# Layer 0's entry: one weight per step, means on ScalarE, squares and dense chunks at other steps, loads in another order

## The diff under test

The weights are made one per step: products 2 to 7 in steps 0 to 5, their additions in steps 1 to 6, in three banks in place of four. VectorE does the sum of tile k first in its step, the negative mean moves to ScalarE, and the multiplication by ln_g follows the writing of tile k-2. The squares go to steps 4, 6, 8 and 10, chunks to steps 7, 9, 11, 12, 13, 15, 17 and 18; the two dummy matmuls of steps 4 and 5 are gone, and six instead of four stand before the first product. The row constants are loaded in two parts, the first 3 of 7 vectors early, and the two dense units come ahead of x's third and fourth quarter. TensorE waits for the small constants in step 3 and no longer before step 0.

```diff
-WARM_UP = 4
+WARM_UP = 6
-        ROW_STEPS = (3, 1)
+        ROW_STEPS = (2, 1)
-        SQUARE_AT = 6
-        CHUNK_STEP = (7, 9, 11, 13, 15, 16, 17, 18)
-        WEFF_BANK = (3, 4, 5, 7)
+        CHUNK_STEP = (7, 9, 11, 12, 13, 15, 17, 18)
+        SQUARE_STEP = (4, 6, 8, 10)
+        WEFF_BANK = (3, 4, 7)
+        FIRST_ROWS = 3 * D
@@ sync (loads)
-            sp.dma_start(row[:, :], rows).then_inc(s_rows, 16)
+            sp.dma_start(row[:, 0:FIRST_ROWS], rows[:, 0:FIRST_ROWS]).then_inc(s_rows, 16)
...
             load_x_rows(1)
+            for s in range(2):
+                sp.dma_start(units[:, 8 + s, :], units0[s]).then_inc(s_dense0, 16)
+            sp.dma_start(row[:, FIRST_ROWS:], rows[:, FIRST_ROWS:]).then_inc(s_more_rows, 16)
             for g in range(2, NGROUPS):
                 load_x_cols(g)
                 load_x_rows(g)
-            for s in range(6):
-                sp.dma_start(units[:, 8 + s, :], units0[s]).then_inc(s_dense0 if s < 2 else s_units0, 16)
+            for s in range(2, 6):
+                sp.dma_start(units[:, 8 + s, :], units0[s]).then_inc(s_units0, 16)
@@ scalar, entry
+                    if l == 0 and st.k - 1 in SQUARE_STEP:
+                        ... (copy of the square, now first in the step)
-                        act.wait_ge(y.stat, t * ROW_STEPS[l] + (2, 1)[l])
+                        act.wait_ge(y.stat, t * ROW_STEPS[l] + 1)
+                        if l == 0:
+                            nc.scalar.activation(neg_mean[:, s:s + 1], row_sum[:, s:s + 1], ACT.Copy, scale=-1.0 / D).then_inc(y.mean, 1)
+                            act.wait_ge(y.mean, t + 1)
@@ vector, prepare
-                for b in range(B):
-                    V.tensor_scalar(bsw[:, b, :], bsT, c2[:, b:b + 1], None, ALU.mult).then_inc(s_bsw, 1)
-                for b in range(2):
-                    add_base(b)
+                for b in range(4):
+                    scale_lora(b)
+                add_base(0)
+                scale_lora(4)
+                scale_lora(5)
+                add_base(1)
+                scale_lora(6)
+                scale_lora(7)
@@ vector, entry
-                    if l == 0 and 1 <= st.k < B // 2:
-                        add_base(2 * st.k)
-                        add_base(2 * st.k + 1)
+                    if l == 0 and st.has(0):
+                        ...
+                        stat.did(V.scalar_tensor_tensor(c_row[:, s, :], ps[t % 3][:, 0:D], 1.0, r("b_base"),
+                                                         ALU.mult, ALU.add, accum_out=row_sum[:, s:s + 1]))
                     if st.has(q + 2):
...
                     if st.has(q):
                         if l == 0:
-                            stat.then(... the sum, as above ...)
-                            stat.then(V.tensor_scalar(neg_mean[:, s:s + 1], row_sum[:, s:s + 1], -1.0 / D, None, ALU.mult))
+                            dve.wait_ge(y.mean, t + 1)
                             stat.did(V.scalar_tensor_tensor(g_row[:, s, :], c_row[:, s, :], neg_mean[:, s:s + 1], r("ln_g"),
                                                             ALU.add, ALU.mult))
+                    if l == 0 and 1 <= st.k < B - 1:
+                        add_base(st.k + 1)
@@ tensor, entry
+                    if l == 0 and st.k < B - 2:
+                        lora_product(st.k + 2)
+                    if l == 0 and st.k in SQUARE_STEP:
+                        g = SQUARE_STEP.index(st.k)
...
-                    elif l == 0 and 4 <= st.k < CHUNK_STEP[0]:
-                        if st.k == 4:
-                            pe.wait_ge(s_weff, B)
-                        keep_awake(1)
-                    if l == 0 and st.k < 3:
-                        for b in range(2 * st.k + 2, 2 * st.k + 4):
-                            lora_product(b)
-            pe.wait_ge(s_small, 32)      # before entry(0); now in step 3
```

More of the change, by code:

```diff
@@ L353, in two_layers @@
         s_qzero = [sem(f"queue_zeroed{l}") for l in range(2)]
-        s_rows = sem("rows_loaded")
+        s_rows = sem("first_rows_loaded")
+        s_more_rows = sem("other_rows_loaded")
         s_xt = [sem(f"x_cols_loaded{i}") for i in range(NGROUPS)]
@@ L398, in two_layers @@
             y.stat = sem(f"row_steps{l}")
+            if l == 0:
+                y.mean = sem("means_made0")
             y.sq = sem(f"squares_summed{l}")
@@ L720, in step @@
                 def step(st):
+                    if l == 0 and st.k - 1 in SQUARE_STEP:
+                        g = SQUARE_STEP.index(st.k - 1)
+                        act.wait_ge(s_prod, g + 1)
+                        nc.scalar.copy(A2_[:, g, :, :].rearrange("p k c -> p (k c)"), ps[5][:, :]).then_inc(s_a2, 1)
                     if st.has(q + 4) and st.tile(q + 4) % GROUP == GROUP - 1:
@@ L766, in step @@
                                              bias=ab1[:, c:c + 1]).then_inc(y.da, 1)
[L767 to L770, removed]
                 if l == 1:
@@ L900, in add_base @@
                 dve.wait_ge(s_weffmm, b + 1)
-                V.tensor_tensor(weff[:, b, :, :].rearrange("p k o -> p (k o)"), ps[WEFF_BANK[b % 4]][:, :], wbaseT, ALU.add).then_inc(s_weff, 1)
+                V.tensor_tensor(weff[:, b, :, :].rearrange("p k o -> p (k o)"), ps[WEFF_BANK[b % 3]][:, :], wbaseT, ALU.add).then_inc(s_weff, 1)
             def prepare():
@@ L912, in prepare, with scale_lora @@
                 dve.wait_ge(s_prep, 4)
-                for b in range(B):
+                def scale_lora(b):
                     V.tensor_scalar(bsw[:, b, :], bsT, c2[:, b:b + 1], None, ALU.mult).then_inc(s_bsw, 1)
-                for b in range(2):
-                    add_base(b)
+                for b in range(4):
[6 more added lines that the diff above has]
+                scale_lora(7)
                 dve.wait_ge(s_rows, 16)
@@ L924, in step @@
                 def step(st):
-                    if l == 0 and 1 <= st.k < B // 2:
-                        add_base(2 * st.k)
-                        add_base(2 * st.k + 1)
+                    if l == 0 and st.has(0):
+                        s, t = st.slot(0), st.tile(0)
+                        stat.start(t)
+                        dve.wait_ge(y.cond_mm, t + 1)
+                        after(dve, y.sq, st, 0, 2)
+                        after(dve, s_res, st, 0, 2)
+                        stat.did(V.scalar_tensor_tensor(c_row[:, s, :], ps[t % 3][:, 0:D], 1.0, r("b_base"),
+                                                         ALU.mult, ALU.add, accum_out=row_sum[:, s:s + 1]))
                     if st.has(q + 2):
@@ L941, in step @@
                         dve.wait_ge(y.lgt, g + 1)
+                        if l == 0 and g == 0:
+                            dve.wait_ge(s_more_rows, 16)
                         lg4 = ps[LOGIT_BANK[l]][:, P:2 * P].rearrange("p (j e) -> p j e", j=GROUP)[:, :, 0:E]
@@ L958, in step @@
                         s, t = st.slot(q), st.tile(q)
-                        stat.start(t)
-                        dve.wait_ge(y.cond_mm, t + 1)
-                        after(dve, y.sq, st, q, 2)
                         after(dve, y.norm, st, q, 2)
                         if l == 0:
-                            after(dve, s_res, st, q, 2)
-                            stat.then(V.scalar_tensor_tensor(c_row[:, s, :], ps[t % 3][:, 0:D], 1.0, r("b_base"),
-                                                             ALU.mult, ALU.add, accum_out=row_sum[:, s:s + 1]))
-                            stat.then(V.tensor_scalar(neg_mean[:, s:s + 1], row_sum[:, s:s + 1], -1.0 / D, None, ALU.mult))
+                            dve.wait_ge(y.mean, t + 1)
                             stat.did(V.scalar_tensor_tensor(g_row[:, s, :], c_row[:, s, :], neg_mean[:, s:s + 1], r("ln_g"),
@@ L970, in step @@
                         else:
+                            stat.start(t)
+                            dve.wait_ge(y.cond_mm, t + 1)
+                            after(dve, y.sq, st, q, 2)
                             stat.did(V.tensor_tensor(c_row[:, s, :], ps[3 + s][:, 0:D], r("bias1"), ALU.add))
-                    if l == 0 and st.k in (SQUARE_AT + 5, SQUARE_AT + 9):
-                        half = (st.k - SQUARE_AT - 5) // 4
+                    if l == 0 and 1 <= st.k < B - 1:
+                        add_base(st.k + 1)
+                    if l == 0 and st.k in (11, 15):
+                        half = (st.k - 11) // 4
                         norms(A2_, half, 4, s_a2, (half + 1) * GENS // 2)
-                    if l == 0 and st.k == SQUARE_AT + 10:
+                    if l == 0 and st.k == 16:
                         largest_norms()
-                    if l == 0 and st.k == SQUARE_AT + 12:
+                    if l == 0 and st.k == 18:
                         largest_of_all()
@@ L1380, in lora_product @@
                 pe.wait_ge(s_bsw, b + 1)
-                if b >= 4:
-                    pe.wait_ge(s_weff, b - 3)
+                if b >= 3:
```

(24 more changed lines are left out.)

## What the kernel has to compute

```python
# conditioning: one effective weight per batch b (8 of them)
out  = einsum('btc,oc->bto', x, W_base) + b_base
lora = einsum('bter,eor,be->bto', einsum('btc,erc->bter', x, As), Bs, w)
c    = out + lora * 2.0
# layer 0 ffn
xn     = layernorm(c) * ln_g + ln_b
abel   = gelu(xn @ aw1 + ab1) @ aw2 + ab2          # dense part, hidden 1024
logits = xn @ gate_w + gate_b                      # 6 experts, top 2
nonabel = moe(xn) @ expm(gens[0]) @ ... @ expm(gens[3])
gate   = sigmoid(concat(abel, nonabel) @ gc_w + gc_b)
x = x + c + abel * (1 - gate) + nonabel * gate
# layer 1: masked mixed weights, RMS-normed experts (14 routed of top 2, 2 shared), added to x
```

## The kernel as it stood

| what | value |
|---|---|
| median of 3 executions | 692.64 us (691.61 to 695.57) |
| profiled execution, own time | 695.27 us |
| its span in the profile | 693.5 us |
| TensorE (PE) busy | 664.8 us, 96% |
| VectorE (DVE) busy | 337.2 us, 49% |
| ScalarE (ACT) busy | 169.4 us, 24% |
| GpSimd (POOL) busy | 180.2 us, 26% |
| chain that ended last | PE 90%, SP's issues 3%, DVE 3%, DMA 2% |

### Its profile

How to read it: one execution, slowest core, us unless ns; L and a number is a source line. 1 busy time by engine, 2 the same in 40 slices (tenths; PEclk the granted TensorE clock), 3 DMA queues, 4 the chain that set the end, 5 groups by cost and what they waited for, 6 DMA issues and landing times.

```text
span 693.5 us, 12856 instructions
## 1 busy us (share of the span) xinstructions
PE 664.8 (96%) x3643; PEld 540.5 (78%) x3644; DVE 337.2 (49%) x908; ACT 169.4 (24%) x377; POOL 180.2 (26%) x239
## 2 busy tenths in 40 slices
PE   8799999989999999999989889989999999999997
PEld 6576678778999999556768647579999999996756
DVE  5655896646544444407477480024444444441063
ACT  1355412212222222031146540201111111111120
POOL 2542377105000000476023307720000000002770
PEclk9999999999999999999999999999999999999999
DMA  8996532472222221379730244221122222221361
GB/s 324 393 388 198 185 129 100 160 274 83 68 68 76 68 68 61 104 213 380 297 122 1 97 208 160 106 76 62 61 76 68 68 76 68 68 68 56 104 188 46
DMA packets 60429, 93.88 MB, mean 135 GB/s; under 512 B 9712, under 2 KB 51568, under 8 KB 57072
## 3 DMA queue, kind: packets, MB, share of 16 engines
q1 hardware_dynamic: 54256, 76.73, 32.0%
q0 software_dynamic: 6144, 16.79, 7.7%
HBM read 59.42 MB, written 34.08 MB: 135 GB/s over the span
## 4 chain that ended last, share of the span: by engine, by line
PE 90%; SPq 3%; DVE 3%; DMA 2%; issue 1%; ACT 1%; DVEq 0%; POOL 0%; ACTq 0%
PE ps L1596 21%; PE ps L1612 21%; PE ps L1652 14%; PE ps L1640 14%; PE ps L1364 5%; PE ps L1520 4%; PE ps L1432 3%; PE ps L1488 2%; PE ps L1503 2%; PE ps L1467 2%; DMA units<-in_units 2%; SPq L504 1%; PE ps L1574 1%; DVE units L1136 1%; DMA z_all<-queue 1%
## 5 line engine op out<-in xcount | busy, mean ns | idle before, releaser
L1596 PEld LDWEIGHTS ps<-ring 128*128 128x128 f32 x1312 | 160.4, 193 | 8.8 <-issue 3.1
L1596 PE MATMUL ps<-ring 128*128 128x128 f32 x1312 | 161.4, 277 | 4.0 <-DVE ring L1229 2.4
L1612 PE MATMUL ps<-units,ring 128*128 x656 | 155.3, 380 | 1.0 <-ACT ring L837 0.5
L1612 PEld LDWEIGHTS ps<-units,ring 128*128 128x128 f32 x656 | 118.3, 190 | 14.7 <-issue 2.0
L697 POOL DMA_INDIRECT z_all<-answer,pos_i x32 | 31.3, 977 | 306.0 <-DMA answer<-ring 296.8
L1652 PE MATMUL ps<-units,ring 128*128 128x256 f32 x448 | 99.6, 384 | 2.2 <-issue 2.2
L1640 PE MATMUL ps<-znt,units 128*128 (+1 forms) x224 | 98.6, 597 | 2.2 <-DVE units L1205 1.0
L1652 PEld LDWEIGHTS ps<-units,ring 128*128 128x128 f32 x448 | 86.2, 193 | 17.6 <-issue 5.9
L1640 PEld LDWEIGHTS ps<-znt,units 128*128 128x128 f32 x224 | 42.6, 192 | 54.2 <-issue 53.2
L672 POOL DMA_INDIRECT queue<-z_all,pos_i x64 | 66.8, 1044 | 60.1 <-DVE table L1083 41.2
L1229 DVE TENSOR_SCALAR ring<-units,col 128x512 f32 x90 | 39.7, 483 | 64.6 <-PE ps L1596 50.7
(11 more groups left out here) (169 smaller groups left out, 653.1 us busy)
## 6 DMA issues: line engine op xcount, KB each, us to landing
units<-in_units SPq DMA_DIRECT2D x24, 1024.0 KB, 12.3
z_all<-queue SPq DMA_DIRECT2D x82, 128.0 KB, 2.0
answer<-ring SPq DMA_DIRECT2D x82, 128.0 KB, 1.7
queue<-units SPq DMA_DIRECT2D x1, 5760.0 KB, 19.9
queue<-ring SPq DMA_DIRECT2D x1, 4736.0 KB, 31.9
units<-in_x_cols SPq DMA_DIRECT2D x4, 512.0 KB, 8.9
res<-in_x_rows SPq DMA_DIRECT2D x4, 512.0 KB, 10.8
units<-in_w1c SPq DMA_DIRECT2D x4, 512.0 KB, 5.3
```

The costliest lines, as they stand in the source:

```text
L1596: i = mm(ps[2 + s][:, c * P:(c + 1) * P], q_w1[:, s, k * HID + c * P:k * HID + (c + 1) * P], q_col[:, s, k, :], start=(k == 0), stop=(k == ...
L1612: i = mm(ps[6 + s][:, 0:D], q_hidc[:, s, c, :], flat[:, bass.ds(at + W2_AT + c * D, D)], start=(c == 0), stop=(c == HC - 1))
```

## A guess before measuring

TensorE was taken to bound the kernel from 31.3 us on, with others holding it up before. The terms 2.3 + 1.8 + 1.5 + 1.5 - 1.5 gave 5.6 us saved, so 687.0 us, range 684.5 to 690.0.

## Timing with the edit

New time over old: 0.9942, so faster.

| | before | changed |
|---|---|---|
| median, 8 executions each, same session | 694.07 us | 689.90 us |
| ratio to before, 95% interval | 1 | 0.9942 (0.9922 to 0.9962) |
| profiled execution, own time | 695.27 us | 691.05 us |
| its span | 693.5 us | 689.2 us |
| first dense outputs start | 64.89 us | 60.53 us |

The account below looks back on a forecast made before the run.

Parts of the forecast that it names:

- The stall of step 7: First dense chunk waiting for units 8 and 9: loading them earlier removes 2.3 us of idling and 1.8 of slow clock.
- The start: Before tile 0: six dummy matmuls bridge TensorE's gap and the small constants are not awaited, about 1.5 us won.
- Steps 1 to 6: Early entry: two dummies dropped, one more square before step 7, one weight per step; 1.5 us won together.
- the empty steps 14 and 16: Late entry: without chunks there, TensorE waits in step 15 behind VectorE's reduction and normalising, some 1.5 us lost.
- The forecast's other claim: Whole kernel: from 31.3 us the chain is nearly all TensorE, so its savings in the entry reach the end.
- The strongest way to the other side: Entry: sum-first order with ScalarE's mean costs 0.5 us in 16 steps, 8 us lost, about 695 us; slower given 0.03.

## Review

### Why the prediction was right in direction and too large in size

The main cause is the place of two loads. The weights of the first dense chunk, units 8 and 9, were loaded behind all of x; TensorE was through with tile 7 at about 29.0 us, waited for them until 31.3 and then ran the chunk at a granted clock of 0.50, 3.52 us in place of 1.72. With these two loads moved forward in the kernel before, and nothing else changed, the first dense outputs started at 60.74 in place of 64.89 us, where the whole change brings them to 60.53: 4.15 of 4.36 us. With the two loads put back last in the changed kernel they started at 63.61 us and the timed gain was gone (ratio 1.0028, 1.0008 to 1.0048, against 0.9942 for the whole change). How large the share of the loads is when timed is less sure: moved forward alone they gave 2.4 us (1.0 to 3.7), the whole change 4.0 (2.6 to 5.4).

The forecast was 5.6 us faster, 687.0 us, counted from a median of 3 executions, 692.64 us. The ratio gives 4.0 us (2.6 to 5.4), and the median of 8 before is 694.07 us. That 689.90 us falls into the forecast range of 684.5 to 690.0 is a matter of 0.1 us and no proof of the sum. Term by term, with the two traces:

- The stall of step 7, 2.3 us of waiting and 1.8 of slow clock, 4.1 together: 4.08 us. Mechanism and size hold for these two executions. But the slow clock was read from a single execution and taken as certain. With the load last in the changed kernel the wait was longer (3.62 us), and the chunk behind it ran at a granted clock of 1.00 in 1.99 us. The early load alone also gained less when timed, 2.4 us (1.0 to 3.7), than in its trace. The trace of before has four stretches at a granted clock of 0.50, one in the entry (31.04 to 34.45 us) and three in layer 1 (from 396, 417 and 465 us), and a mean of 0.990. Without one of them its mean would be 0.992, and 19 of the 23 timed executions stood at 0.992 or above; 0.002 of 693 us is 1.4 us. That the stretch of the entry is the one missing in some of them is argued from these means, not shown.
- The start, 1.5 us from six dummies and the later wait for constants: 0.98 us between the two traces. In the four other traces with six dummies tile 0 started at 7.81 to 8.21 us, 1.5 to 1.9 earlier than the 9.72 of before, so the term was right for these, and the trace of the change had a late start. With four dummies back tile 0 started at 9.20 us and its product was slow (1.83 us). The later wait for the constants is the smaller part: from the start of the first eight slow passes to tile 0 it took 3.54 us with four dummies and no such wait, 3.78 before and 4.11 with the early load alone, so the wait cost 0.2 to 0.6 us.
- Steps 1 to 6, 1.5 us from the dropped dummies, the early square and even steps: 1.18 us. VectorE still sets some of these steps: TensorE waited 1.01 us for the first normalised tile and 0.45 us for the last added weight. Moving the mean to ScalarE helps: with it back on VectorE the stretch from tile 0 to the dense outputs took 53.15 in place of 51.79 us.
- Against it, 1.5 us for the empty steps 14 and 16: 1.88 us. The place and the cause were right. The waits there are 0.35 and 1.23 us, the second behind VectorE's reduction of 1.21 us; the remaining 0.30 us is not traced to any one wait. With the chunk of step 17 at step 16 the 1.23 us were gone and 0.44 us came in their place in step 18.

The step that failed is the size of the terms in the sum, not the mechanism. Between the two traces the stall's term held and the three others all missed one way (0.52, 0.32 and 0.38 us, together 1.2 of the 5.6). The late loss of 1.88 in place of 1.5 us repeats: from the start of chunk 0 to the outputs the kernel with the early load alone took 31.92 us, the changed kernel 32.07 with one square of 1.73 us less. The miss of the start does not repeat and belongs to that execution. When timed, it is the stall's term that came out small, 2.4 us (1.0 to 3.7) for the early load alone in place of 4.1; the part of it that rests on one execution is the 1.8 us of slow clock, and how often the kernel before meets it stays open.

Apart from the load order, the rest of the change won 2.16 us up to step 7 and lost 1.88 again by the end of the entry, in the traces. Here an earlier start of work on TensorE paid little, because VectorE, which feeds the later steps, could not go as fast.

The forecast's other claim, that what the entry saves the end gets, held: from the dense outputs on 628.6 us became 628.7, and 628.2 to 630.0 in the other traces. The strongest way to the other side, a loop through VectorE and ScalarE that costs 0.5 us in each step, did not come: the mean on ScalarE made the stretch from tile 0 to the outputs 1.36 us shorter.

### What to carry to other kernels

Look first for the load that ends a wait on the chain, and ask whether its bytes could go ahead of others that are needed later: here 2 MB ahead of x's second half gave nearly all that a rewrite of the whole entry gave in the traces (4.15 of 4.36 us), and more than half of it when timed (2.4 of 4.0, with wide intervals). A clock level read from one execution is a chance and not a term: book it as a range. When work is moved from late steps into early idle time, check what then covers the slower engine in the late steps. And compare stretches from a mark inside the trace, such as the start of tile 0, since the start itself moved by 0.9 us between executions of the same first steps.

### What the runs showed of the hardware

How long TensorE waits did not tell what clock it gets next: after 2.28 us chunk 0 ran at 0.50, after 3.62 us in another kernel at 1.00. At the very start the passes take twice as long (8 in 3.75 us, later 1.89) while the granted clock in the rows reads 1.00. That 1.00 is no measurement: the list of clock grants packed with each trace has no entry before the first grant of full speed, and the rows count the time before it as 1.00. That first grant stands at 10.55 us before, at 10.19 with the early load alone and at 10.82 with four dummies, but at 5.19, 5.33, 5.60, 5.90 and 7.21 us in the five traces with six dummies, the last being that of the change. So with the gap bridged full speed came 3.0 to 5.6 us sooner, by an amount that differed between executions on the same instructions: tile 0 started at 8.21, 7.81, 7.95, 8.10 and 8.74 us (the first of these waited 0.23 us for VectorE on top). The Trainium skill, page "TensorE: Matmul & The Clock Gate", section "What's actually happening", calls the number of slow matmuls at the start "run-variable"; these traces agree, with 4.82 to 5.49 us for the twelve passes of the six dummies and 1.89 to 2.26 for the eight behind them.

In layer 1, far from the change, the same moves about. Timeline of TensorE before, the same 64 and the same 16 matmuls as in the fence below it:

```profile
415.73 15.74 PE L1652 MATMUL ps<-units,ring 128*128 128x256 f32 x64 [2.21 <-issue]
...
463.35 2.68 PE L1596 MATMUL ps<-ring 128*128 128x128 f32 x16 [2.38 <-DVE ring L1229]
```

And after:

```profile
411.58 14.05 PE L1674 MATMUL ps<-units,ring 128*128 128x256 f32 x64 [2.20 <-issue]
...
455.66 0.88 PE L1387 MATMUL ps<-con,z_all 128*128 128x128 f32 x4 [1.70 <-DMA z_all<-queue]
458.67 3.75 PE L1618 MATMUL ps<-ring 128*128 128x128 f32 x16 [2.13 <-DVE ring L1252]
```

After equal waits of 2.2 us the 64 matmuls took 15.74 us before and 14.05 after, with granted clocks of 0.59 and 1.00 from 416 to 420 us; the 1.7 us so won were lost behind it, to a wait of 1.70 us for the queue of layer 1 and to 3.75 in place of 2.68 us for the 16 matmuls (0.50 from 460 to 464 us after, 1.00 before). The early load alone showed 14.05 and 3.76 us, and the changed kernel with its chunks at the old steps 15.74 and 3.60, so neither pattern belongs to one version. Such shifts of one to two microseconds, in places the edit does not touch, are as large as the side effects that were in question here.
